# Cross attention on one core: another layout for the shuffled weights, and two value copies moved ahead of exponentials

## The chip, the cores and the metric

The kernel runs on one core of a Trainium2 chip. A core has a matrix engine (TensorE, PE), a vector engine (VectorE, DVE), an activation engine (ScalarE, ACT), a general engine (GpSimd, POOL) and a queue processor for transfers (SyncE, SP). Each runs its own instructions in order, and they meet at semaphores. The metric is device time in microseconds (us): 844.02 us is the median of three runs of the kernel before (843.39 to 845.82).

## The reference

One layer on an input `x` of 16 batches x 64 rows x 512 columns, all in float32. It has three parts: a cross attention to a context of 1601 keys, a self attention with low-rank corrections, and a gated mixture of 20 experts. The change touches the cross attention alone:

```python
def proj(x, w):
    return (x @ w.T).reshape(B, -1, H, D_K).transpose(0, 2, 1, 3)
query, key_, value = proj(q, w_q), proj(k, w_k), proj(v, w_v)
scores = jnp.einsum('bhqd,bhkd->bhqk', query, key_) / jnp.sqrt(D_K)
scores = jnp.where(mask == 0, NEG, scores)
attn = jax.nn.softmax(scores, axis=-1)
out = jnp.einsum('bhqk,bhkd->bhqd', attn, value)
...
x = x + _L0_xattn_ref(_layernorm(x, axis=-1), ctx_1024, ctx_1024, mask, w_q, w_k, w_v, w_o)
```

There are 16 heads of 32 columns, 64 queries for each batch. The mask is the same for all batches.

## The kernel before, in words

The cross attention goes over the keys in chunks of 400. A chunk that is masked out as a whole adds nothing, so the kernel computes from the mask how many chunks it has to visit; for these inputs it is one. A chunk is 16 items, one for each batch, numbered n. All of it stands in functions called `cross`, one for each engine.

For one item, PE makes the keys (`k_part`, four groups of four heads), the values (`v_part`, three or four tiles of 128 keys, since 400 isn't a multiple of 128 and a tile may span two batches), the scores (`s_part`, two halves of 8 heads; a pair of heads shares the 128 partitions, 64 queries each, and is called p8, 0 to 7), and then the product of weights and values (`pv_part`, L332, two halves). That product needs the weights with keys on the partitions, and it comes one item late: while item n is in work, the halves of item n-1 are multiplied.

The order on PE for an item is: `k_part` 0 to 2, scores half 0, product half 0 of item n-1, `k_part` 3, first value tile, scores half 1, product half 1 of item n-1, remaining value tiles.

DVE takes maxima of the scores (`maxima`, L1203), ACT exponentiates two p8 at a time (`exps(n, seg, g)`, L800) and sums, DVE takes reciprocals (`share`, L1144), POOL multiplies (L1640). Then the weights are turned in two steps. DVE transposes blocks of 32 x 32 (`turn`, L1193): for a p8, 128 partitions x 512 columns are 16 blocks side by side, written into `square`, a view of a buffer named `raw`. After that the blocks still stand on the partitions of the query they came from. SP then moves them between groups of 32 partitions (`shuffle`, L1801): for each half it issues 16 copies, one for each pair of source group `a` and target group `to`, from `square` into `pt`. Each copy is 32 partitions x 2 KB = 64 KB. SP begins a half when the four transposes of this half are done (`v_pt`) and the product that last read this half of `pt` is through (`p_pv`); PE begins a product half when all 16 copies have landed (`d_sh`).

SP's order is: half 1 of item n-1, the context load of item n+2, half 0 of item n. DVE's order at the end of an item is: copy of the product (`o_first`, L1155, waits for product half 1 of item n-1), maxima for p8 4 to 7, `share(2)`, `turn(n,2)`, `share(3)`, `turn(n,3)`, `turn(n,4)`, and then, in the next item, `turn` of 5, 6 and 7.

ACT copies each value tile from PSUM to `vv` (`value`, recorded at L745, the line of the helper that makes all plain copies). A value copy waits for its tile (`p_v`) and for both product halves of the item before (`p_pv` at 2n), since these read `vv`. `at` and `freed` give three banks of PSUM in turn to key groups and value tiles: PE may write a bank once the copy that reads the third use before is done.

Of the kernel before, what the change touches and what calls it, by code (L numbers as in the profile page):

```python
# [17 lines left out]
def perceiver(nc, t, out):  # L18
# [9 lines left out]
    with root:  # L28
        def sem(name):
            return root.enter_context(nc.semaphore(name))  # L30

        def sb(name, shape, dt=f32, es=root):
            return es.enter_context(nc.sbuf_tensor(name, shape, dt))
# [20 lines left out]
        raw = sb("raw", [128, 2, 4, D])  # L54
# [33 lines left out]
        second = ExitStack()  # L88
        pp = sb("pp", [128, 8 * D + PW], f32, second)
        pt = sb("pt", [128, 2, 4, 4, 128], f32, second)  # L90
        square = [raw[:, 1 - h].rearrange("p k n -> p (k n)").rearrange("p (o i x) -> p o i x", o=4, i=4) for h in range(2)]
        excl = pt[:, 1, 3].rearrange("p a c -> p (a c)")[:, 512 - CW:512]
        rl = sb("rl", [128, 2, 8], f32, second)
        second.close()
# [83 lines left out]
        S = {n: sem(n) for n in names}  # L178
# [7 lines left out]
        d_sh = (S["d_sh0"], S["d_sh1"])  # L186
# [18 lines left out]
        def made(n):  # L205

            return 25 * (n // 8) + (0, 4, 7, 10, 13, 16, 19, 22)[n % 8]
# [14 lines left out]
        def frame(p8):  # L222
            return pp[:, D * p8 + PW:D * p8 + D]
# [21 lines left out]
        def at(what, i):  # L245
            return pb[use_of[what, i] % 3]
# [10 lines left out]
        def tensor(pe):  # L257
# [63 lines left out]
            def pv_part(n, half):  # L321

                pe.wait_ge(d_sh[half], 256 * (n + 1))
                if half == 0:
                    pe.wait_ge(S["a_v"], made(n + 1))
                    if n:
                        pe.wait_ge(S["v_o"], n)
                for c in range(2):
                    for i4 in range(4):
                        for j in range(4):  # L330
                            g = 2 * half + c
                            last = pe.matmul(turned[32 * j:32 * j + 32, g, :].rearrange("p (a q) -> p a q", a=2),  # L332
                                             vv[:, (25 * (n // 8) + 3 * (n % 8) + i4) % 4, 128 * g + 32 * j:128 * g + 32 * j + 32],
                                             pt[:, half, 2 * c:2 * c + 2, i4, 32 * j:32 * j + 32],
                                             start=(i4 == 0), stop=(i4 == 3))
                last.then_inc(S["p_pv"], 1)

# [405 lines left out]
        def scalar(act):  # L743
            def copy(dst, src):
                return act.activation(dst, src, ACT.Copy)  # L745

            def weight_hi(dst, src, arrived):
                act.wait_ge(*arrived)
                copy(dst[0][:, :, :], src).then_inc(S["a_w"], 1)
# [7 lines left out]
            def context(n):  # L757
                act.wait_ge(S["d_ctx"], 16 * (n + 1))
                if n >= 2:
                    act.wait_ge(S["p_v"], made(n - 1))  # L760
                if n % 2 and shared(n):
                    copy(chi[:, :, LEAD - shared(n):LEAD], craw[:, :, CW - shared(n):CW])
                copy(chi[:, :, columns(n)], craw[:, :, :]).then_inc(S["a_ctx"], 1)

            def k_part(n, g):
                act.wait_ge(S["p_k"], 4 * n + g + 1)
                if n:
                    act.wait_ge(S["p_s"], 8 * (n - 1) + 4 * (g // 2) + 4)
                copy(kk[:, g, :], at("k", 4 * n + g)[:, 0:CW]).then_inc(S["a_k"], 1)
# [6 lines left out]
            def early_hi(i):  # L776
                dst = early(oh[0], i).rearrange("p c (b q) -> p c b q", b=2)
                return copy(dst, acct[:, 2 * i:2 * i + 2, :].rearrange("p b (c q) -> p c b q", c=4))
# [7 lines left out]
            def value(n, j):  # L786
                act.wait_ge(S["p_v"], j + 1)
                if n:
                    act.wait_ge(S["p_pv"], 2 * n)
                else:  # L790
                    act.wait_ge(S["p_ids"], 3)
                copy(vv[:, j % 4, :], at("v", j)[:, :]).then_inc(S["a_v"], 1)

            def exps(n, seg, g):
                b, s = n - 16 * seg, n % 2
                for p8 in (2 * g, 2 * g + 1):
                    bias = nmn[:, s, p8:p8 + 1] if seg else nm[:, b, p8:p8 + 1]
                    total = lsn[:, s, p8:p8 + 1] if seg else ls[:, b, p8:p8 + 1]
                    act.wait_ge(S["v_max"], 8 * n + p8 + 1)
                    act.activation(frame(p8), frame(p8), ACT.Exp, bias=bias, scale=-1.0,  # L800
                                   accum_out=total).then_inc(S["a_exp"], 1)
                if seg:
                    act.wait_ge(S["v_cor"], 4 * (n - 16) + g + 1)
                    act.activation(cor[:, s, 2 * g:2 * g + 2], cor[:, s, 2 * g:2 * g + 2],
                                   ACT.Exp).then_inc(S["a_cor"], 1)

            def cross(seg):
                for n in range(16 * seg, 16 * seg + NB):
                    values = list(range(made(n), made(n + 1)))
                    if seg and n == 16 * seg:  # L810
                        context(n)
                    if n:
                        k_part(n, 0)
                    if n + 1 < 16 * seg + NB:
                        context(n + 1)
                    if n:
                        k_part(n, 2)
                    if n == 0:
                        act.wait_ge(S["p_q"], 8)
                        weight_hi(wh[0], raw[:, 0], (d_raw[0], 48))  # L820
                    exps(n, seg, 0)
                    exps(n, seg, 1)
                    exps(n, seg, 2)
                    value(n, values[0])
                    exps(n, seg, 3)
                    value(n, values[1])
                    for j in values[2:]:
                        value(n, j)
                    if not seg and 0 <= n - SPLIT < 2:
                        act.wait_ge(S["v_o"], 2 * (n - SPLIT) + 2)  # L830
                        early_hi(n - SPLIT).then_inc(S["a_h"], 1)
                if not seg:
                    for i in range(2, EARLY):
                        act.wait_ge(S["v_o"], 2 * i + 2)
                        act.wait_ge(S["p_o"], i - 1)
                        early_hi(i).then_inc(S["a_h"], 1)
# [15 lines left out]
            act.wait_ge(S["v_ids"], 5)  # L852
            count = act.value_load(ids[0:1, 5:6], min_val=1, max_val=5)
            cross(0)
            guards = []
            for seg in range(1, NC_):
                guards.append(act.If(count > seg))
                guards[-1].__enter__()
                cross(seg)
# [113 lines left out]
            for step in range(STEPS):  # L973
                if step < 8:
                    i = step
# [4 lines left out]
                if 0 <= step - 1 < 8:  # L980
                    i = step - 1
# [15 lines left out]
                if 0 <= step - 2 < 8:  # L997
                    i = step - 2
                    c = slice(i * 128, i * 128 + 128)
# [62 lines left out]
        def vector(dve):  # L1062
# [123 lines left out]
            def turn(n, p8):  # L1186

                half, j = divmod(p8, 4)
                dve.wait_ge(S["g_pn"], 8 * n + p8 + 1)
                if n and j == 0:  # L1190
                    dve.wait_ge(d_sh[half], 256 * n)
                c = D * p8 + PW - CW * (n % 8) % 128
                dve.transpose(square[half][:, :, :, 32 * j:32 * j + 32].rearrange("p o i x -> p i o x"),  # L1193
                              pp[:, c:c + 512].rearrange("p (i o x) -> p i o x", i=4, o=4)).then_inc(S["v_pt"], 1)

            def maxima(n, seg, g):
                b, s = n - 16 * seg, n % 2
# [14 lines left out]
            def cross(seg):  # L1212
# [4 lines left out]
                for n in range(first, last + 1):  # L1217
                    old = n > first
                    if old:
                        for p8 in (5, 6, 7):  # L1220
                            turn(n - 1, p8)
# [9 lines left out]
                    if n:  # L1231
                        k_part(n, 3)
                    share(n, 1, seg)
                    turn(n, 0)
                    turn(n, 1)
                    if old and seg:
# [197 lines left out]
            for step in range(STEPS):  # L1434
                if step < 8:
                    i = step
# [9 lines left out]
                if step < 8:  # L1446
                    i = step
# [7 lines left out]
                if 0 <= step - 2 < 8:  # L1455
                    i = step - 2
                    c = slice(i * 128, i * 128 + 128)
# [301 lines left out]
        def sync(sp):  # L1759
# [34 lines left out]
            def shuffle(n, half):  # L1794

                sp.wait_ge(S["v_pt"], 8 * n + 4 * half + 4)
                if n:
                    sp.wait_ge(S["p_pv"], 2 * n - 1 + half)
                for a in range(4):
                    for to in range(4):  # L1800
                        sp.dma_start(pt[32 * to:32 * to + 32, half, a],  # L1801
                                     square[half][32 * a:32 * a + 32, to]).then_inc(d_sh[half], 16)

            def cross(seg, chunk):
                first, last = 16 * seg, 16 * seg + NB - 1
# [229 lines left out]
```

## Time and profile before

| | |
|---|---|
| median of three runs | 844.02 us |
| the profiled execution | 844.02 us |
| its span, first to last instruction | 842.1 us |
| PE busy | 683.3 us, 81% |
| DVE busy | 446.6 us, 53% |
| ACT busy | 324.2 us, 39% |
| POOL busy | 287.9 us, 34% |
| granted clock of PE over the span | 0.912 |
| the 16 items of the cross attention | from about 76 to 535 us |

The shares are averages over stages with different limits. The granted clock is a share of full speed (2.4 GHz); it has two levels here, 1.00 and 0.50, and a mean between them means that the stretch ran at both. "PEld" is PE's loading of weights, "SPq" an issue of a transfer on SP's queue: its duration is the time for which SP is held by the issue, not that of the transfer. "Landing" is the time from an issue to the transfer's last semaphore. PE's matmuls are pipelined, so rows that follow one another overlap.

### The profile page before, as it was taken

The page shows a single profiled execution, that of the slowest core. Times are in us where ns is not written, and L with a number is a line of the kernel's source. Part 1 is how long each engine was busy: PE and PEld are TensorE (multiplying, and loading weights), DVE is VectorE, ACT ScalarE, POOL GpSimd, SP SyncE. Part 2 cuts the span into 40 slices and gives each one's busy share as a digit, 9 for nine tenths or more (in the row PEclk, how much of TensorE's full clock was granted, in tenths as well). Part 3 has the DMA queues.
Part 4 walks back from the last instruction along what each step waited for, and adds up shares of the span by engine and source line. Part 5 has one row for each costly group of instructions (what it writes and reads, how often), then busy time and mean ns, then how long its engine had stood idle before and what let it go on. Part 6 is the DMA issues. An engine that isn't in the chain of part 4 may idle for free.

```text
span 842.1 us, 16195 instructions
## 1 busy us (share of the span) xinstructions
PE 683.3 (81%) x6305; PEld 559.2 (66%) x6305; DVE 446.6 (53%) x1002; ACT 324.2 (39%) x601; POOL 287.9 (34%) x259
## 2 busy tenths in 40 slices
PE   1997888878877988788697777699999975899980
PEld 1885667657666866676576665588877853688860
DVE  5816444444443535454445324265537646799975
ACT  2434323323332423342233212153345634189960
POOL 0004332424242333333242332234112512578630
PEclk9998898999899899999999898799999997599995
DMA  8402433343334334443433242511100274599928
GB/s 301 152 4 74 106 92 104 108 118 85 103 103 114 86 102 109 98 108 97 118 81 102 60 97 62 161 51 63 52 2 28 74 278 151 172 384 404 363 78 299
DMA packets 54842, 108.30 MB, mean 129 GB/s; under 512 B 12245, under 2 KB 12629, under 8 KB 53731
## 3 DMA queue, kind: packets, MB, share of 16 engines
q1 hardware_dynamic: 50354, 98.74, 38.5%
q0 software_dynamic: 4400, 8.41, 2.7%
q8 instruction: 54, 0.88, 0.4%
q14 instruction: 34, 0.27, 0.1%
HBM read 66.13 MB, written 13.44 MB: 94 GB/s over the span
## 4 chain that ended last, share of the span: by engine, by line
SPq 37%; PE 35%; ACT 7%; DMA 7%; DVE 7%; issue 6%; POOL 0%; DVEq 0%; ACTq 0%; POOLq 0%
SPq L1801 36%; PE bank L191 9%; PE bank L193 8%; PE bank L192 8%; ACT pp L800 5%; DMA pt<-raw 4%; PE bank L332 3%; PE bank L197 3%; DVE raw L1193 1%; DMA raw<-in_wq 1%; PE bank L438 1%; DVE x_sb L1614 1%; DMA wr<-scratch_ys 1%; PE bank L548 1%; DMA raw<-in_w2q 1%
## 5 line engine op out<-in xcount | busy, mean ns | idle before, releaser
L1640 POOL TENSOR_SCALAR pp<-pp,rl 128x400 f32<-128x400 f32 x128 | 162.8, 1287 | 292.2 <-DVE rl L1144 292.2
L800 ACT ACTIVATE pp<-pp,acc 128x400 f32<-128x400 f32 x128 | 79.1, 620 | 205.4 <-DVE acc L1203 205.4
L332 PE MATMUL bank<-pt,vv 128*32 128x64 f32 x2048 | 45.2, 255 | 81.8 <-DMA pt<-raw 81.7
L332 PEld LDWEIGHTS bank<-pt,vv 128*32 128x32 f32 x2048 | 38.8, 132 | 103.5 <-DMA pt<-raw 103.5
L1193 DVE STREAM_TRANSPOSE raw<-pp 128x512 f32<-128x512 f32 x128 | 84.7, 689 | 15.3 <-POOL pp L1640 15.3
L191 PE MATMUL bank<-chi,wk 128*128 128x400 f32 x256 | 92.2, 360 | 0.0
L193 PE MATMUL bank<-chi,wk 128*128 128x400 f32 x256 | 90.0, 352 | 0.0
L192 PE MATMUL bank<-clo,wk 128*128 128x400 f32 x256 | 90.0, 351 | 0.0
L191 PE MATMUL bank<-wv,chi 128*128 128x512 f32 x200 | 88.8, 444 | 0.0
L192 PE MATMUL bank<-wv,chi 128*128 128x512 f32 x200 | 85.4, 427 | 0.0
L193 PE MATMUL bank<-wv,clo 128*128 128x512 f32 x200 | 84.2, 421 | 0.0
L1203 DVE CUSTOM_DVE_ANT_0 pp<-bank,cap 128x400 f32<-128x400 f32 x128 | 65.7, 570 | 17.6 <-PE bank L316 17.6
L191 PE MATMUL bank<-wh,xu 128*128 128x512 f32 x152 | 64.6, 425 | 0.7 <-DVE xu L1066 0.7
L1155 DVE COPY acc<-bank 128x256 f32<-128x256 f32 x16 | 6.8, 425 | 103.3 <-PE bank L332 103.3
L193 PE MATMUL bank<-wh,xu 128*128 128x512 f32 x152 | 61.4, 404 | 0.0
L1066 DVE TENSOR_TENSOR clo<-craw,chi 128x1600 fp32r<-128x1600 f32 (+3 forms) x22 | 31.2, 1443 | 56.8 <-ACT chi L745 56.8
L192 PE MATMUL bank<-wh,xu 128*128 128x512 f32 x152 | 60.8, 400 | 0.0
L191 PEld LDWEIGHTS bank<-wv,chi 128*128 128x128 f32 x200 | 42.6, 213 | 12.8 <-issue 3.7
L191 PEld LDWEIGHTS bank<-chi,wk 128*128 128x128 f32 x256 | 49.5, 193 | 2.3 <-issue 0.5
L192 PEld LDWEIGHTS bank<-clo,wk 128*128 128x128 f32 x256 | 49.7, 194 | 0.6
L193 PEld LDWEIGHTS bank<-chi,wk 128*128 128x128 f32 x256 | 49.3, 193 | 0.0
L193 PEld LDWEIGHTS bank<-wv,clo 128*128 128x128 f32 x200 | 41.9, 209 | 10.2
(235 smaller groups left out, 1306.3 us busy)
## 6 DMA issues: line engine op xcount, KB each, us to landing
pt<-raw SPq DMA_DIRECT2D x512, 64.0 KB, 2.0
wr<-in_We SPq DMA_DIRECT2D x13, 1024.0 KB, 11.3
craw<-in_ctx SPq DMA_DIRECT2D x16, 800.0 KB, 4.6
raw<-in_We SPq DMA_DIRECT2D x8, 1024.0 KB, 10.0
acc<-in_We SPq DMA_DIRECT2D x6, 1024.0 KB, 10.7
scratch_xn<-acc SPq DMA_DIRECT2D x16, 256.0 KB
wr<-scratch_ys SPq DMA_DIRECT2D x8, 512.0 KB, 8.2
x_sb<-in_x SPq DMA_DIRECT2D x2, 1024.0 KB, 8.2
```

What stands on the lines that cost most here:

```text
L191: pe.matmul(o, lhs[0], rhs[0], start=start, stop=False)
L192: pe.matmul(o, lhs[0], rhs[1], start=False, stop=False)
L193: return pe.matmul(o, lhs[1], rhs[0], start=False, stop=stop)
L197: last = pe.transpose(bank[0:n, k * 128:(k + 1) * 128], of(k), ident)
L332: last = pe.matmul(turned[32 * j:32 * j + 32, g, :].rearrange("p (a q) -> p a q", a=2), vv[:, (25 * (n // 8) + 3 * (n % 8) + i4) % 4, 128 ...
L438: last = pe.matmul(pb[bank_of("wl", 4 * j + k)][:, g * 128:(g + 1) * 128], raw[:, 1, g, k * 128:(k + 1) * 128], mbd[:, j, :], start=True, ...
L800: act.activation(frame(p8), frame(p8), ACT.Exp, bias=bias, scale=-1.0, accum_out=total).then_inc(S["a_exp"], 1)
L1066: return dve.tensor_tensor(dst, src, hi.bitcast(f32), ALU.subtract)
L1193: dve.transpose(square[half][:, :, :, 32 * j:32 * j + 32].rearrange("p o i x -> p i o x"), pp[:, c:c + 512].rearrange("p (i o x) -> p i o ...
L1203: dve.tensor_tensor_reduce(out=frame(p8), in0=scores[:, p8 % 4, :], in1=cap[:, :], scale=-1.0, scalar=nm[:, b, p8:p8 + 1] if seg else 3e38 ...
L1640: pool.tensor_scalar(frame(p8), frame(p8), rl[:, n % 2, p8:p8 + 1], None, ALU.mult).then_inc(S["g_pn"], 1)
L1801: sp.dma_start(pt[32 * to:32 * to + 32, half, a], square[half][32 * a:32 * a + 32, to]).then_inc(d_sh[half], 16)
```

## The change

Two edits, both in the cross attention.

The layout. `square` is now 16 blocks in the order in which they stand in the source, so that DVE writes block b at offset 128 b; before, blocks of one target group `to` (called o in the view) were put next to each other. `pt` is read with the key tile i4 as the outer and the source group `a` as the inner index. SP's copies therefore have four pieces of 128 elements (512 B) on each side, at a step of 512 elements, where they had one run of 512 elements (2 KB). Number of copies, bytes, semaphores and waits are the same.

The order on ACT. The copy of an item's first value tile stands before `exps(2)` instead of after it, and that of the second before `exps(3)` instead of after it.

```diff
-        square = [raw[:, 1 - h].rearrange("p k n -> p (k n)").rearrange("p (o i x) -> p o i x", o=4, i=4) for h in range(2)]
+        square = [raw[:, 1 - h].rearrange("p k n -> p (k n)").rearrange("p (b x) -> p b x", b=16) for h in range(2)]
...
-                                             pt[:, half, 2 * c:2 * c + 2, i4, 32 * j:32 * j + 32],
+                                             pt[:, half, i4, 2 * c:2 * c + 2, 32 * j:32 * j + 32],
...
                     exps(n, seg, 0)
                     exps(n, seg, 1)
+                    value(n, values[0])
                     exps(n, seg, 2)
-                    value(n, values[0])
+                    value(n, values[1])
                     exps(n, seg, 3)
-                    value(n, values[1])
                     for j in values[2:]:
                         value(n, j)
...
-                dve.transpose(square[half][:, :, :, 32 * j:32 * j + 32].rearrange("p o i x -> p i o x"),
-                              pp[:, c:c + 512].rearrange("p (i o x) -> p i o x", i=4, o=4)).then_inc(S["v_pt"], 1)
+                dve.transpose(square[half][:, :, 32 * j:32 * j + 32],
+                              pp[:, c:c + 512].rearrange("p (b x) -> p b x", b=16)).then_inc(S["v_pt"], 1)
...
+                of = square[half].rearrange("p (i a) x -> p a i x", a=4)
                 for a in range(4):
                     for to in range(4):
-                        sp.dma_start(pt[32 * to:32 * to + 32, half, a],
-                                     square[half][32 * a:32 * a + 32, to]).then_inc(d_sh[half], 16)
+                        sp.dma_start(pt[32 * to:32 * to + 32, half, :, a, :],
+                                     of[32 * a:32 * a + 32, to]).then_inc(d_sh[half], 16)
```

## Rows read from the trace of the kernel before

**Rows 1.** The page's chain that ended last: shares of the span by line.
```profile
SPq L1801 36%; PE bank L191 9%; PE bank L193 8%; PE bank L192 8%; ACT pp L800 5%; DMA pt<-raw 4%; PE bank L332 3%; PE bank L197 3%; DVE raw L1193 1%; DMA raw<-in_wq 1%; PE bank L438 1%; DVE x_sb L1614 1%; DMA wr<-scratch_ys 1%; PE bank L548 1%; DMA raw<-in_w2q 1%
```

**Rows 2.** SP's waits, 76 to 535 us: waiter, releaser, total, times, longest.
```profile
SPq L1801 <- DVE raw L1193: 122.8, 16, 12.3
```

**Rows 3.** Timeline of SP, one item: start, duration, engine, line, operands, count.
```profile
221.04 20.91 SPq L1801 DMA_DIRECT2D pt<-raw  x32
242.00 0.58 SPq L1780 DMA_DIRECT2D craw<-in_ctx  x1
```

**Rows 4.** The chain over the end of this item: start, us, what.
```profile
241.36 2.03 DMA pt<-raw
...
243.44 1.69 PE bank L332 x64
...
247.44 0.17 ACT vv L745
...
247.82 1.34 ACT pp L800 x4
...
249.26 0.70 DVE raw L1193
...
249.98 0.51 SPq L1801
```

**Rows 5.** Timeline of ACT: `exps(3)` and second value copy, items 1 and 15.
```profile
103.17 0.62 ACT L800 ACTIVATE pp<-pp,acc 128x400 f32<-128x400 f32 x1
...
105.04 0.60 ACT L745 ACTIVATE vv<-bank 128x512 f32<-128x512 f32 x1 [0.54 <-PE bank L193]
...
510.66 0.62 ACT L800 ACTIVATE pp<-pp,acc 128x400 f32<-128x400 f32 x1
...
511.93 0.60 ACT L745 ACTIVATE vv<-bank 128x512 f32<-128x512 f32 x1
```

**Rows 6.** Timeline of PE and ACT, item 9: twelfth value matmul, start of `exps(3)`.
```profile
334.28 0.39 PE L193 MATMUL bank<-wv,clo 128*128 128x512 f32 x1
...
334.43 0.62 ACT L800 ACTIVATE pp<-pp,acc 128x400 f32<-128x400 f32 x1
```

**Rows 7.** Windows: stretch, length, busy PE, PEld, DVE, ACT, POOL, clock, DMA share, GB/s.
```profile
98.50:105.00 6.50, 6.49 (x77) 5.43 (x78) 3.56 (x13) 3.04 (x9) 1.92 (x2) 0.59 0.32 119
330.60:334.70 4.10, 4.10 (x77) 3.48 (x78) 2.94 (x11) 1.99 (x6) 0.36 (x1) 1.00 0.50 190
506.30:511.90 5.60, 5.60 (x77) 4.72 (x78) 3.09 (x11) 2.96 (x9) 1.33 (x2) 0.70 0.00 0
231.20:232.70 1.50, 0.00 (x0) 0.00 (x0) 1.50 (x7) 0.88 (x3) 0.00 (x0) 1.00 0.44 105
239.80:243.40 3.60, 0.02 (x4) 0.00 (x0) 0.00 (x0) 0.00 (x0) 0.00 (x0) 1.00 0.50 107
232.70:239.80 7.10, 7.08 (x104) 5.55 (x104) 2.50 (x9) 1.68 (x6) 5.10 (x4) 1.00 0.42 100
```

**Rows 8.** Timeline of SP: one, four, four and two pieces per partition (L1847, L1869, L1932).
```profile
540.93 0.33 SPq L1847 DMA_DIRECT2D raw<-in_w2k  x1
...
589.46 0.38 SPq L1869 DMA_DIRECT2D raw<-in_We  x1
...
680.63 3.44 SPq L1869 DMA_DIRECT2D wr<-in_We  x4
...
821.94 3.98 SPq L1932 DMA_DIRECT2D wr<-scratch_ys  x8
```

**Rows 9.** The page's DMA issues: KB each, us to landing; `gw` issued at 542.87.
```profile
pt<-raw SPq DMA_DIRECT2D x512, 64.0 KB, 2.0
...
bro<-in_bro SPq DMA_DIRECT2D x1, 284.0 KB, 5.4
...
gw<-in_wg SPq DMA_DIRECT2D x1, 12.0 KB, 4.0
```

**Rows 10.** Timeline of DVE: the last transpose of an item.
```profile
223.91 0.71 DVE L1193 STREAM_TRANSPOSE raw<-pp 128x512 f32<-128x512 f32 x1 [0.55 <-POOL pp L1640]
```

## The prediction

> **What bounds the kernel now.** I read the chain that ended last first. Its largest part by far, 36% of the span, is one line of SyncE's queue, L1801, the issues of the copies `pt<-raw` [rows 1]. They belong to the cross attention, about 76 to 535 us, 16 items of some 29 us. Then the waits: SP waits before L1801 sixteen times, 122.8 us in all, for the transposes of L1193, and for nothing else there [rows 2]. SP's timeline of one item shows why: 32 copies one behind another take 20.91 us, 0.65 each with the pauses, the context load adds 0.58, and then SP is idle until 249.98 [rows 3]. The chain over that idle time [rows 4] gives the loop: last copy issued 241.36, landed 2.03 later; the second half of the weights-by-values product (L332) 1.69; DVE copies its result out and takes four maxima; ACT does the exponentials of pairs 4 and 5, a value copy (`vv<-bank`), then the exponentials of heads 6 and 7 from 247.82 (1.34); DVE turns p8=3 (0.70); SP starts again at 249.98. So an item is 32 issues + one landing + about 6.5 us of PE, DVE and ACT, all in series. Anything added to an issue counts 32 times an item (512 in all), anything added to the serial part once an item.
>
> **Part 1, the order on ACT.** The first value copy goes ahead of `exps(2)`, the second ahead of `exps(3)`. The first one costs nothing: its product was finished before the L332 product, so it can run while DVE still takes maxima, in ACT's idle time, and is over before the exponentials start; this also takes it out from between `exps(2)` and `exps(3)` (the 0.17 of `ACT vv` in [rows 4]). The second is a new wait on the path. PE makes `values[1]` directly behind the L332 product: twelve matmuls, and ACT must now wait for the last before it does the exponentials of heads 6 and 7. Queued behind this wait are `exps(3)`, DVE's `share(3)` and `turn(n,3)`, and the whole train of SP. The price is end of those matmuls + 0.04 + 0.48 (how far apart ACT starts a value copy and what follows it) minus the present start of `exps(3)`. First item with it: the copy started at 105.04 as soon as its data was there, `exps(3)` at 103.17: 105.04 + 0.48 - 103.17 = 2.35. Last item: 511.93 + 0.48 - 510.66 = 1.75 [rows 5]. I took the same difference for all 15 items (1 to 15; item 0 has no product ahead of it): all positive, 0.76 to 2.69, mean 1.85, sum 27.8 us. They differ by TensorE's clock: mean 0.59 in the first case and 0.70 in the last, after a wait of PE of 3.6 us, while the cheapest item ran at 1.00 all through: its twelfth matmul ended at 334.28 + 0.39 = 334.67, so 334.67 + 0.52 - 334.43 = 0.76 [rows 6, 7]. Ends for this part: 15 x 0.76 = 11 if the clock were always full, 15 x 2.69 = 40 if it were always as low as in the worst item. I take 28.
>
> Nothing is hidden by the move in return: the value copies free banks of PSUM earlier, but PE does not wait for them; it waits for copies to land, 1.5 and 3.6 us an item without a matmul running [rows 7].
>
> **Part 2, the copies.** Number of copies, bytes and waits stay. Each now moves, per partition, four pieces of 512 B instead of one of 2 KB, on both sides. No row shows this form, so I go by the nearest ones [rows 8]. Alone, a load of one piece per partition keeps SP for 0.33, one of four pieces for 0.38: +0.05, for 512 pieces where a copy here will have 128. In a train, loads of two pieces per partition took 3.98 / 8 = 0.50 each, which is less than the 0.65 of today's copies; four 1 MB loads of four pieces each took 3.44 / 4 = 0.86, most of it in the last. So per issue the ends are 0.50 - 0.65 = -0.15 (x512 = -77 us) and 0.86 - 0.65 = +0.21 (x512 = +108 us). I stay near the pair of lone loads, since it differs in the number of pieces alone, and below it, because two pieces ran cheaper than one in a train: +0.03, x512 = +15 us.
> The landing of the last copy of an item counts once. A load of 128 pieces of 96 B (`gw`) issued at 542.87 landed 4.0 later at 546.9, 0.2 behind the load ahead of it (541.32 + 5.4 = 546.7) [rows 9]. So 128 small pieces are moved in 0.2 at most; I add 0.1 an item for the 96 additional pieces, 2 us. Ends 0 and 3.
> The DMA engines have room: in a stretch where only such copies and no load ran, their share was 0.42, that is 0.42 x 0.65 = 0.27 us of each engine's time per copy out of 0.65 [rows 7].
>
> **Part 3, transposes and matmuls.** The transposes write the same 512 columns in 16 pieces at one step of 128 instead of 4 x 4 at two steps. One (p8=3) is on the path in each item; the last of the second half ends at 223.91 + 0.71 = 224.6 [rows 10], 6.7 us before SP comes to it (16 issues behind 221.04), so the others are under cover, and would stay so if each took 1 us longer. The L332 matmuls read 2 x 32 columns at another step. I take 0 for both; ends, from a tenth of the rows' 0.70 and 1.69, are +-0.24 an item, +-4 us.
>
> **The sum.** The profiled execution took 844.0 us, 842.1 of span and 1.9 around it, and equals the median of the runs. 844 + 28 + 15 + 2 + 0 = 889 us.
>
> What is late next: nothing replaces the path, it is only longer (about 32.0 instead of 29.1 us an item). PE's wait ahead of the first L332 product grows from 1.5 to about 1.5 + 1.85 + 1.0 = 4.3 us, as long as the one after which its clock falls today. The stretch behind it is 7.1 us at full clock with 3.6 us of slack behind it [rows 7]. If its first half runs at 1.2 GHz it takes 3.5 more, and still fits; if all of it does, the next product is 3.5 late, 15 x 3.5 = 52 us more at worst. On the other side, PE's fall may then come in this stretch instead of the one where ACT waits, and part 1 would shrink towards 11. I leave both out of the sum and in the range.
>
> **Rivals.**
> (a) Issues become cheaper. The copies' form is what makes them 0.65, and more, shorter pieces split better, as the train at 0.50 suggests: 844 + 28 - 77 = 795, faster. From -0.055 per issue on it outweighs part 1 and the sign turns. Against it: the trains at 0.50 come from HBM and have 128 partitions, where these have 32, and the lone loads show pieces costing more. 10%.
> (b) Only a small loss: the issues stay at 0.65 and the clock is mostly full when ACT waits: 844 + 11 + 2 = 857, in a band from 850 to 866. The cheapest item shows it possible; only 2 of 15 were like that. 17%.
> (c) Issues or engines choke on the pieces. At 0.86 an issue: 844 + 28 + 108 + 2 = 982. If a piece of 512 B kept an engine as long as one of 2 KB does, a copy would take 4 x 0.27 = 1.08 us, more than 0.65, and the time would be 844 + 28 + 512 x 0.43 = 1092. For it: no row has such pieces on both sides in SBUF. Against: the 128 pieces of 96 B above took 0.2. 9%, all of it above 940.
> The Trainium skill (DMA: Bandwidth & Descriptors, Why small descriptors are slow) has a fixed overhead of about 3 cycles per packet on trn2, 256/32 + 3 = 11 for 256 B, and says that SBUF-to-SBUF transfers do not suffer from small ones; by that page (an estimate) four pieces of 512 B need 76 cycles where one of 2 KB needs 67, and case (c) would not come. Its table of specifications puts the smallest piece at full rate at 512 B, just the size here. No run here shows either yet.
> (d) No change (within 0.3%): the wait for `values[1]` is off the path, or all terms cancel. The chain speaks against it: `exps(3)` is on it in every item. 4%.
>
> **How the numbers follow.** My forecast, both terms positive and between 866 and 940, has 60%; 889 is its sum. The range takes in (b) and, upward, part of what the clock and a dearer issue could add: 850 to 940. It leaves out (a), (c) and (d), 23% together. What a measurement of this kernel can tell from no change is about 0.3%, 2.5 us. Faster: (a), 0.10. Same: (d), 0.04. Slower: the rest, 0.86.
>
> **What would show it.** Part 1: in the changed profile ACT's `vv<-bank` stands ahead of the exponentials of heads 6 and 7 and waits for `PE bank L193`, and PE bank L193 appears in the chain in each item; the time from the start of the second L332 product to SP's next copy is 8.3 us instead of 6.5. If it stays at 6.5, part 1 is wrong. Part 2: 32 copies take 21.9 us instead of 20.9; the median landing stays near 2.1. If the issue is below 0.60 or above 0.75, part 2 is wrong, and with it the time. Part 3: `raw<-pp` stays at 0.63 to 0.71 us. The clock: if the stretch behind the first L332 product shows a granted clock well below 1.00 in most items, the range's upper half is where it went.

## The result, and the profile after

The changed kernel takes 872.55 us (870.51 to 875.64, four runs) against 843.83 us of the kernel before (four runs): 1.034 times as long, 95% interval 1.030 to 1.037. The forecast was 889, the range 850 to 940. The direction and the mechanism were right, and 28.7 us were lost where 45 were forecast.

The profiled execution has a span of 868.4 us, 26.3 more than before. The waits over the items, 76 to 561 us (waiter, releaser, total us, times, longest):

```profile
ACT vv L745 <- PE bank L332: 199.3, 15, 14.4
...
PE bank L332 <- DMA pt<-raw: 98.2, 31, 7.2
...
ACT vv L745 <- PE bank L193: 38.0, 33, 2.6
```

The same view of the kernel before, 76 to 535 us:

```profile
ACT pp L800 <- DVE acc L1203: 199.5, 30, 15.0
...
ACT vv L745 <- PE bank L193: 39.5, 25, 2.2
```

Before, ACT's long wait was in the exponentials; now the first value copy has it, as it stands ahead of them and waits for the product. The last line of each view holds the waits of value copies for their own tiles. Its total is no larger than before (38.0 against 39.5), so the total shows nothing: what is new is that one of these waits stands ahead of `exps(3)`. The chain over one item shows it there (start, us, what), and SP's timeline the two trains that follow:

```profile
226.64 1.94 PE bank L332 x64
228.58 0.73 PE bank L191
229.31 0.43 PE bank L192
...
233.26 0.25 PE bank L193
233.53 0.03 ACT vv L745
...
234.02 1.33 ACT pp L800 x4
```

```profile
236.18 21.55 SPq L1802 DMA_DIRECT2D pt<-raw  x32
257.77 0.59 SPq L1780 DMA_DIRECT2D craw<-in_ctx  x1
265.98 21.50 SPq L1802 DMA_DIRECT2D pt<-raw  x32
```

In [rows 4] the chain went from the product through DVE into ACT, and no value matmul stood in it. Now it goes through all twelve of them, and `exps(3)` begins at 234.02, 7.4 us after the product's start, where it was 4.4 in [rows 4] (247.82 - 243.44). SP begins again 9.5 us after the product's start here. That is one of the dearest items; read in this way over the 15 items, the distance from the start of the second product half to SP's next copy is 7.76 us in the mean, against 6.50 before. The distance from a train's first issue to its last is 20.93 against 20.52, from the last issue to the product 2.14 against 2.09. Together 15 x 1.26 + 16 x 0.41 + 15 x 0.05 = 18.9 + 6.6 + 0.8 = 26.3 us, which is all that the span grew by.

The page's lines on the queue (packets, MB, share of the 16 engines) and on the copies:

```profile
q1 hardware_dynamic: 99506, 98.74, 39.6%
...
pt<-raw SPq DMA_DIRECT2D x512, 64.0 KB, 2.1
```

The queue's line before:

```profile
q1 hardware_dynamic: 50354, 98.74, 38.5%
```

### The profile page after: what moved, and what is told of

Its sections match the earlier page's. It is cut to its first block, busy times and chain, and to the rows that moved or that the text cites. A ratio compares the mean times of both kernels' runs of the same rounds, so it can differ in the third digit from the quotient of the medians.

```text
span 868.4 us, 16195 instructions
## 1 busy us (share of the span) xinstructions
PE 692.3 (80%) x6305; PEld 570.1 (66%) x6305; DVE 444.1 (51%) x1002; ACT 326.3 (38%) x601; POOL 287.9 (33%) x259
## 3 DMA queue, kind: packets, MB, share of 16 engines
q1 hardware_dynamic: 99506, 98.74, 39.6%
## 4 chain that ended last, share of the span: by engine, by line
PE 41%; SPq 35%; DVE 7%; DMA 7%; issue 5%; ACT 4%; POOL 0%; ACTq 0%; POOLq 0%; DVEq 0%
SPq L1802 35%; PE bank L191 11%; PE bank L192 10%; PE bank L193 10%; DMA pt<-raw 4%; PE bank L332 3%; PE bank L197 3%; ACT pp L800 2%; DVE raw L1193 2%; DMA raw<-in_wq 1%; PE bank L438 1%; DVE x_sb L1614 1%; DMA wr<-scratch_ys 1%; DMA raw<-in_w2q 1%; PE bank L548 1%
## 5 line engine op out<-in xcount | busy, mean ns | idle before, releaser
L332 PE MATMUL bank<-pt,vv 128*32 128x64 f32 x2048 | 51.3, 276 | 99.4 <-DMA pt<-raw 99.4
L332 PEld LDWEIGHTS bank<-pt,vv 128*32 128x32 f32 x2048 | 44.4, 147 | 121.1 <-DMA pt<-raw 121.1
L745 ACT ACTIVATE vv<-bank 128x512 f32<-128x512 f32 x50 | 29.9, 598 | 237.9 <-PE bank L332 199.3
L191 PE MATMUL bank<-chi,wk 128*128 128x400 f32 x256 | 97.8, 382 | 0.0
L192 PE MATMUL bank<-clo,wk 128*128 128x400 f32 x256 | 94.8, 370 | 0.0
L193 PE MATMUL bank<-chi,wk 128*128 128x400 f32 x256 | 94.2, 368 | 0.0
L1193 DVE STREAM_TRANSPOSE raw<-pp 128x512 f32<-128x512 f32 x128 | 82.8, 684 | 5.1 <-POOL pp L1640 5.1
L191 PE MATMUL bank<-wv,chi 128*128 128x512 f32 x200 | 85.2, 426 | 0.0
L192 PE MATMUL bank<-wv,chi 128*128 128x512 f32 x200 | 82.5, 412 | 0.0
L193 PE MATMUL bank<-wv,clo 128*128 128x512 f32 x200 | 81.5, 408 | 0.0
L1131 DVE COPY kk<-bank 128x400 f32<-128x400 f32 x32 | 18.3, 572 | 103.9 <-PE bank L193 103.9
L191 PEld LDWEIGHTS bank<-chi,wk 128*128 128x128 f32 x256 | 53.6, 210 | 3.1 <-issue 2.0
L192 PEld LDWEIGHTS bank<-clo,wk 128*128 128x128 f32 x256 | 53.3, 208 | 0.7
L193 PEld LDWEIGHTS bank<-chi,wk 128*128 128x128 f32 x256 | 53.0, 207 | 0.1
```

Source lines behind the costliest of these rows:

```text
L191: pe.matmul(o, lhs[0], rhs[0], start=start, stop=False)
L192: pe.matmul(o, lhs[0], rhs[1], start=False, stop=False)
L193: return pe.matmul(o, lhs[1], rhs[0], start=False, stop=stop)
L1193: dve.transpose(square[half][:, :, 32 * j:32 * j + 32], pp[:, c:c + 512].rearrange("p (b x) -> p b x", b=16)).then_inc(S["v_pt"], 1)
```

## Experiments

All times are medians; each ratio is to the kernel before on the same chip, with its 95% interval. "Distance P" is the mean over the 15 items from the start of the second product half to SP's next copy.

### Each part of the change alone

**e1, the order on ACT alone.** The kernel before with `exps(1), value(0), exps(2), value(1), exps(3)`.

> Only the order on ACT is changed; the layout is that of before. Theory W (the wait for values[1] on ACT is the cost): the time from the start of the second product half to SP's next copy is 7.7 us as in the changed kernel, against 6.5 before; 15 items x 1.25 = 19 us, so 862 to 866 us, with trains of 32 copies at 20.5 us as before. Theory L (the layout is the greater part: short pieces hold up issues, landings or the product): 850 or less. Theory C (the changed kernel is slow because TensorE's clock is lower, whatever lowered it): the clock stays near 0.91 here and the time at or below 855.

Measured: 868.20 us, 1.027 (1.022 to 1.032), 2 us above the band of theory W. Distance P is 8.15, more than the 7.7 expected; the trains are as before (20.44).

**e2, the layout alone.** All edits of the change except those in ACT's `cross`.

> Only the layout (view of square, pt, transposes, copies with four pieces of 512 B); the order on ACT is that of before. Theory W: an issue is held 10 ns longer (0.601 against 0.591 us), 512 x 10 ns = 5 us, a landing 0.07 to 0.1 later once an item, 1.5 us: 850 to 852 us. Theory L: 860 to 866 us. In both the step between copies in a train is 0.643 us against 0.633.

Measured: 851.83 us, 1.009 (1.006 to 1.012), as expected; distance P is 6.37, the trains are 20.92. The two ratios multiply to 1.036, the change's own 1.034. So about three quarters of the loss are the order and one quarter is the layout. The issues, in e1 and then in e2 (duration of one in ns, min/median/max, first and last start):

```profile
L1801 SPq DMA_DIRECT2D pt<-raw x512: 507/591/1760, 75.8 to 556.5; - x171
```

```profile
L1802 SPq DMA_DIRECT2D pt<-raw x512: 585/601/1897, 77.6 to 540.7; - x171
```

The step is 10 ns in the median, 512 x 0.010 = 5.1 us, and the shortest issue, the 0.51 of a train's first one, is now 0.585. Theory L and theory C fall: the clock over e1's span is 0.900 and that over e2's 0.899, while their times differ by 16 us.

**e4 and e9, each of the two moves alone,** on the kernel before.

e4:

```diff
                     exps(n, seg, 1)
+                    value(n, values[0])
                     exps(n, seg, 2)
-                    value(n, values[0])
                     exps(n, seg, 3)
                     value(n, values[1])
```

e9:

```diff
                     exps(n, seg, 2)
                     value(n, values[0])
+                    value(n, values[1])
                     exps(n, seg, 3)
-                    value(n, values[1])
```

> The kernel before with one move only: the first value copy ahead of exps(2); the second stays behind exps(3). Theory W: this move has no wait (its product is ready and the product half it needs is what DVE waits for too); it takes 0.48 us of ACT's work out from between exps(2) and exps(3), which stand on the path: 15 x 0.48 = 7 us, so 836 to 838 us. Rival: the copy delays exps(2) by as much as it frees exps(3), and nothing changes: 843 to 845 us.

Measured for e4: 837.51 us, 0.991 (0.987 to 0.995). The first move by itself makes the kernel faster, as expected; distance P is 6.02. In the chain over an item no value copy stands between the exponentials any more (in [rows 4] there was one), and SP starts 6.05 us after the product's start:

```profile
241.54 1.69 PE bank L332 x64
...
244.19 1.51 ACT pp L800 x5
...
245.96 0.81 ACT pp L800 x3
...
247.59 0.51 SPq L1801
```

> The kernel before with the other move only: the second value copy stands ahead of exps(3), the first stays behind exps(2), so both are between exps(2) and exps(3). Theory W: ACT waits for values[1] anyway, and the first copy fits into that wait; the same as with both moved, a ratio to before of 1.02 to 1.03, 862 to 869 us. Rival: the two copies add up on the path, then 0.48 us an item more, 7 us above that run, 872 to 876 us.

Measured for e9: 870.50 us, 1.030 (1.024 to 1.036), distance P 8.23. The time lies just above the 862 to 869 of theory W and below the rival's 872. That is e1 again (1.027) within the intervals: where ACT waits for the second tile, no value of the first copy's place can be measured.

### The wait, taken away at its source

The changed kernel with PE's value tiles made earlier, so that ACT finds the second one ready.

**e3, only the second tile earlier.**

```diff
                     s_part(n, 1)
+                    v_part(n, values[1])
                     if old:
                         pv_part(n - 1, 1)
...
-                    for j in values[1:]:
+                    for j in values[2:]:
```

> The changed kernel, but PE makes the second value tile before the second product half instead of behind it, in the 3.6 us in which it waits for the copies to land. ACT then finds values[1] ready and the wait has no object. Theory W: the time from the second product half to SP's next copy falls from 7.8 to 6.7 us or less, and the time to 843 to 852 us (what is left is the layout's 7 us, less what a better filled TensorE gives back). Theory L: no more than 5 us below the changed kernel, 867 or more. Theory C: PE's mean clock rises above 0.91 in the items and the gain goes with it; with the wait gone and the clock as low as before it would stay above 862.

Measured: 861.06 us, 1.019 (1.015 to 1.023), a miss: theory W had 843 to 852. Distance P fell to 5.99, 1.77 less than in the changed kernel, 15 x 1.77 = 26.5 us, but only 11.5 came out. The windows of one item show the rest (length, busy PE, PEld, DVE, ACT, POOL, clock, DMA share, GB/s):

```profile
263.40:268.30 4.90, 0.04 (x5) 0.00 (x0) 2.15 (x9) 2.55 (x8) 2.54 (x2) 0.90 0.46 96
268.40:281.00 12.60, 12.60 (x121) 10.27 (x125) 1.85 (x4) 0.00 (x0) 2.55 (x2) 0.77 0.52 123
```

PE is without work for 4.9 us ahead of the first product half, runs the stretch behind it at a mean clock of 0.77, and is then busy without a gap to the second half, 12.6 us, where SP needs some 10.3 from one half to the other. The second half began 3.12 us after the last issue in the mean instead of 2.14: PE itself had become late, by 15 x 1.0 = 15 us. My expectation had counted the second tile into a gap of 3.6 us that is only there while the clock is full.

**e5, both tiles one place earlier.** The first value tile goes ahead of the first product half, the second ahead of the second half.

```diff
                     s_part(n, 0)
+                    v_part(n, values[0])
                     if old:
                         pv_part(n - 1, 0)
                     if n:
                         k_part(n, 3)
-                    v_part(n, values[0])
                     s_part(n, 1)
+                    v_part(n, values[1])
                     if old:
                         pv_part(n - 1, 1)
...
-                    for j in values[1:]:
+                    for j in values[2:]:
```

> The changed kernel with PE's value tiles one place earlier each: the first stands before the first product half, the second before the second; only the third stays behind it. The sum of PE's work between the two product halves is then that of before (7.1 us at full clock), where the run with only the second tile moved had 3 us more and PE came late to the second half. Theory W: the wait of ACT for values[1] has no object and nothing new is late; the time from the second product half to SP's next copy is 6.5 us or less, and the time 847 to 853 us, that of the layout alone. If the order cost something beyond that wait (a longer ACT queue, banks, the clock), it stays above 857.

Measured: 848.63 us, 1.006 (1.003 to 1.008). ACT's order is the one of the change, letter for letter, and 24 us of the loss are gone; what is left, 0.6%, is the layout's 0.9% or less. Distance P is 6.30 against 7.76 in the changed kernel, 15 x 1.46 = 22 us. ACT's timeline of one item:

```profile
252.28 0.57 ACT L746 ACTIVATE vv<-bank 128x512 f32<-128x512 f32 x1
252.76 0.62 ACT L801 ACTIVATE pp<-pp,acc 128x400 f32<-128x400 f32 x1
```

The second value copy has no wait in brackets, and `exps(3)` starts 0.48 behind it. With this the cause of the greater part is shown: not the queue's length on ACT, but the tile that ACT waits for, made behind the product. What PE's new order could be worth by itself is what e6 asks.

**e6, the same order of PE with e4's order on ACT.**

> The kernel before with the first value copy moved and PE's value tiles one place earlier each. Theory W: exps(3) did not wait for the second tile here, so PE's order does not matter for the path: the same as with the first copy alone, 835 to 839 us. Theory C (a fuller PE between waits keeps its clock up and that is worth time by itself): 830 or less.

Measured: 833.65 us, 0.987 (0.983 to 0.991), 1 us below theory W's band. The interval overlaps e4's, so a value of the fuller PE is not shown; at most it is a few us, not 24. Distance P is 5.81 against 6.02.

### The path itself: issues on two queues

Since 32 issues in series are the largest part of the path, e7 gives six of the second half's 16 copies to ACT, in its idle time between `exps(1)` and `exps(2)`. It starts from e4: the layout of the kernel before, the first value copy moved. The diff shows ACT's side, against e4; `ACT_COPIES` is 6, `copy_rows` issues one copy, and SP issues the other ten of this half.

```diff
+            def shuffle(n):
+                act.wait_ge(S["v_pt"], 8 * n + 8)
+                if n:
+                    act.wait_ge(S["p_pv"], 2 * n)
+                for c in range(16 - ACT_COPIES, 16):
+                    copy_rows(act, 1, *divmod(c, 4))
...
                     exps(n, seg, 1)
+                    if n > 16 * seg:
+                        shuffle(n - 1)
                     value(n, values[0])
```

> As the run with the first copy alone, but of the 16 copies of the second half SP issues 10 and ACT 6, in the 12 us in which ACT is idle between exps(1) and exps(2). Theory W holds the 32 issues on SP for the greatest part of the path: with 6 of them in parallel the second half lands 6 x 0.63 = 3.8 us earlier, PE is ready for it 3.6 us earlier than today, so 2.5 to 3.6 us an item, 785 to 802 us. Rival: both queues share what generates the descriptors, issues on two queues take twice as long each, and nothing is won: 834 to 842 us.

Measured: 787.76 us, 0.931 (0.925 to 0.937), as expected. Of this e4 had 0.991 already, so the six issues are worth 6% (787.76 against 837.51). An item in the timeline:

```profile
238.68 0.52 ACTq L260 DMA_DIRECT2D pt<-raw  x1
239.22 0.87 ACTq L260 DMA_DIRECT2D pt<-raw  x1
...
240.12 4.22 ACTq L260 DMA_DIRECT2D pt<-raw  x4
245.37 0.58 SPq L1796 DMA_DIRECT2D craw<-in_ctx  x1
...
247.89 1.10 PE L338 MATMUL bank<-pt,vv 128*32 128x64 f32 x64
```

The two queues issue side by side, and in this item the second product half follows the scores without a wait: an item takes 25.8 us in the mean instead of 28.6 in e4 and 29.1 before. By the Trainium skill (DMA: Bandwidth & Descriptors, Issuing engines are not separate DMA queues) transfers started on several engines run on the same 16 DMA engines, and one saves only the time on the sequencer, which is usually small beside the transfer. The first half is borne out by e10 and e11 below, where a load on SP's queue holds up copies of ACT's. The second does not hold for these trains: an issue holds SP for 0.59 us, a copy each engine for 0.27.

**e8, the same with PE's tiles as in e5.**

> The same with PE's value tiles one place earlier each. With the second half landing as early as PE can take it, PE's order counts: between the halves stands the same work as before, behind the second half one tile less. Theory W: between 5 us less and 5 us more than the run with ACT's six issues alone.

Measured: 799.42 us, 0.948 (0.942 to 0.955), a miss: slower than e7 by 12 us, more than I allowed. The profiled spans are only 5 us apart (791.4 and 786.3) and the items equally long, 25.9 and 25.8; these 5 us are there from the start, as item 0's second product half begins at 99.3 against 95.0. What the other 7 us are stays open.

**e10, eight copies on ACT instead of six.**

> As the run in which ACT issues 6 of the 16 copies of the second half, but 8. Theory W: with 6, PE was idle for 0.6 us ahead of the second half and the last copy of the two queues already lands when PE is ready; with 8, ACT's train becomes the later one (it starts when exps(1) is done). Within 5 us of that run, 783 to 793 us; if SP's train still set the end, 8 us less, 776 to 781 us.

Measured: 826.87 us, 0.981 (0.978 to 0.984), a miss by more than 30 us. The chain points to a reason. Its landings above 3.6 us, the first, that of the item below, the longest and the last of 13 (the expectation of e11 says 14), and the end of one item in the timeline:

```profile
123.83 4.25 DMA pt<-raw
...
265.69 4.42 DMA pt<-raw
...
434.13 5.41 DMA pt<-raw
462.20 3.83 DMA pt<-raw
```

```profile
260.92 5.38 ACTq L260 DMA_DIRECT2D pt<-raw  x6
264.76 0.58 SPq L1796 DMA_DIRECT2D craw<-in_ctx  x1
270.15 0.95 PEld L338 LDWEIGHTS bank<-pt,vv 128*32 128x32 f32 x36 [4.52 <-DMA pt<-raw]
```

SP, done with its eight, issued the 800 KB context load at 264.76, with ACT's last two copies still to be issued (its train ends at 266.3). In the chain the last of them, issued at 265.69, takes 4.4 us to land instead of 2.0, and PE waits for it.

**e11 and e12, the load held back** until the half has landed, with eight and with six copies on ACT.

```diff
                     if n + 2 <= last:
+                        sp.wait_ge(d_sh[1], 256 * n)
                         context(n + 2, n + 2 - first, chunk)
```

> The run with eight copies on ACT, but SP waits until the second half has landed (32 copies of the two queues) before it issues the context load. With eight on ACT the landing of ACT's last copy took 3.7 to 5.4 us in 14 items and stood in the chain; SP had issued an 800 KB load before it. Theory Q (the load's packets on SP's queue hold up ACT's copies): the landing falls to 2.0 to 2.6 us, the time by 14 x 2.2 = 30 us, to 790 to 800 us. Rival (the issues on ACT are themselves slow, or start too late, behind exps(1)): the landing stays and the time stays above 815.

> The run with six copies on ACT and the same wait of SP. Theory Q: in the profile with six copies a landing of 5.0 and one of 4.6 us stood in the chain, so a few items gain 2 to 3 us and the rest nothing: 775 to 786 us, at or below the 788 of that run. If the later load makes ACT late with the next context copy, slower than 790.

Measured: e11 791.02 us, 0.937 (0.933 to 0.942), as expected; e12 789.41 us, 0.935 (0.931 to 0.939), a miss. In e11 the landings are back at 2 us (the longest ones in the chain):

```profile
299.55 2.06 DMA pt<-raw
326.46 2.06 DMA pt<-raw
```

So theory Q stands: the load on the other queue held up the last copies. The rival, that ACT's issues are slow or late, falls, since they are the same here. For six copies the later load changes nothing that can be measured (0.935 against 0.931); there I had expected a small gain, and it did not come. The best versions are e7 and e12, some 7% below the kernel before and 10% below the changed one.

## Why the prediction was right, and where its terms were off

**What bounds the kernel.** The loop of 32 issues, a landing and 6.5 us of engines in series held in each reading; e7 shows it from the other side.

**Part 1, the order.** The step was right: a wait for the second tile in front of `exps(3)`, with SP's train behind it. e9 and e5 show it as a cause: it comes back with the second copy's move alone and goes when the tile is made earlier. Its size was 28 us; the order alone cost (8.15 - 6.50) x 15 = 24.8 in e1's profile, the changed kernel has 18.9 in its own. The term was mis-sized by the clock. I had taken the end of the twelfth matmul from the old profile, where only 2 of 15 items ran from the product to this matmul at full clock. In e1 it was 2 again, with fewer of the dearest kind (a clock below 0.60): one where there had been four. In the changed kernel it was 7 of 15. Windows of two items, clock in the third number from the right: the first pair is one item, the stretch between the product halves and the one where ACT waits; the last line is the wait of another.

```profile
247.90:259.20 11.30, 9.33 (x104) 7.69 (x104) 1.85 (x4) 0.00 (x0) 3.23 (x3) 0.76 0.47 98
259.20:263.30 4.10, 4.05 (x77) 3.47 (x78) 2.88 (x11) 1.94 (x5) 0.30 (x1) 1.00 0.54 194
226.60:233.50 6.90, 6.86 (x77) 5.71 (x78) 3.09 (x11) 1.93 (x5) 2.28 (x2) 0.55 0.29 112
```

The prediction named this: PE's idle time ahead of the first half would grow (it went from 1.66 to 3.57 us in the mean; I had 4.3), the fall might come in the stretch behind it, where there is slack, and part 1 would shrink towards 11. It left this out of the sum, and in the changed kernel that is most of the miss in this term. But the condition that it gave does not carry it alone: in e1 the idle time grew as well (3.30 us) and the clock fell behind the first half in 13 of 15 items, as it did in the changed kernel, and still only 2 ran the later stretch at full clock. With the layout alone (e2, 2.26 us) it was 6. So in these profiles the relief came with the new layout, to which the prediction had given no part in this; no run shows why, and as each is one execution (e1's four times spread over 8 us), some of it may be chance. The prediction also read the falls as following a wait of 3.6 us: that holds for the first item it quotes (3.63), but ahead of the last PE had waited 2.08, and the cheapest item kept its clock after 3.10. The other way, a PE too late for the second half, did not come in the changed kernel (last issue to product 2.14 us); it did come in e3.

I had also called the first copy's move free and counted nothing for what it takes out from between `exps(2)` and `exps(3)`. In the change that is right, as the wait covers it (e9). By itself it is a gain of 7 us (e4).

**Part 2, the copies.** Forecast +0.03 us an issue, 15 us; measured +0.010 in the median, the trains 0.41 longer, 6.6 us. The lone loads that I went by ([rows 8], 0.33 and 0.38) gave the right sign and a size more than twice too large, three times by the median. The landing, forecast +0.1 an item, is 2.1 instead of 2.0 on the page, 0.05 by the distances. Rivals (a) and (c) both fall: an issue became neither cheaper nor much dearer. The ground of (a), that the form makes today's copies 0.65, was a misreading: an issue held SP for 0.59 in the median with 0.04 behind it, and the mean was raised by 20 of the 512 that took 0.65 to 1.92. Each of these overlaps a transfer of the queue "instruction" in the trace. The DMA engines carried the pieces with ease. On the queue's line 39.6% of 868.4 us is 343.9 where 38.5% of 842.1 was 324.2: 19.7 us more of each engine over 512 copies, 0.038 on 0.27, or 14%. The Trainium skill's count (DMA: Bandwidth & Descriptors, Why small descriptors are slow), 76 cycles for 67, is 13% by an estimate; the trace agrees. The same section says that transfers from SBUF to SBUF do not suffer. In the engines' time these did, by those 14%; it stayed hidden because a copy kept an engine for 0.31 us of the 0.64 from one issue to the next.

**Part 3, transposes and matmuls.** Nothing, as forecast: L1193 has a mean of 684 ns against 689 on the pages. L332's mean rose from 255 to 276 ns, but its range stayed (219 to 316 before, 218 to 318 after): more of them ran at the lower clock.

**Rival (b)**, a small loss of 850 to 866 us, was nearer than its 17% say: the time lies 6.6 us above its band, issues stayed within 0.01 of what they were, and a fuller clock where ACT waits came in 7 items of 15.

## What to carry to other kernels

Before moving an instruction ahead of another on an in-order engine, ask when its input is made, not only whether the instruction is short: a copy of 0.6 us cost 1.3 to 1.7 us an item because its tile came late, and the same order was free once the producer was moved too. Where a train of small transfers is the path, count the issues and not the bytes: four times the pieces cost 2% an issue, and six of 32 issues on an idle engine's queue gave 6% of the kernel. A transfer that is in no hurry is better not issued while the last small ones of another queue are under way, where these stand on the path: with eight copies on ACT that was worth 4%, with six nothing that could be measured.

## What the runs showed of the hardware

An issue of a 32-partition copy between places in SBUF holds its queue for 0.59 us in a train, with one piece per partition, and for 0.60 with four; two queues (SP and ACT) issue at once, at 0.59 and 0.62 in the median of e7 (0.62 and 0.74 in the mean). The engines' time for such a copy grew by 14% when its piece of 2 KB per partition became four of 512 B. A copy of 64 KB that lands in 2.0 us took 3.7 to 5.4 in e10, when an 800 KB load was issued on the other queue beside the last ones, and 2.06 again in e11, when the load came later.
